# Expert tiles of 256 and 128 slots in an expert's order, weights gathered once per stay of an expert

### What is the reference?

```python
x = layernorm(x + attention(x))                     # 4 x 4096 x 1024, 16 heads
normed = rmsnorm(x) * norm_weight
topk_w, topk_idx = top_k(softmax(normed @ router_weight.T), 2)   # normalized weights
for e in range(8):                                  # HID = 2816
    gate, up = split(normed @ gate_up_weight[e].T)
    out_e = (silu(gate) * up) @ down_weight[e].T
    moe_out = moe_out + combine[..., e, None] * out_e
x = layernorm(x + alpha * moe_out)
```

### What was edited?

- The slots are 16 tiles of 256 (M) and 7 of 128 (S), 4992 in all, in the order M S M, M S M, ..., M M. The routing arithmetic on VectorE gives each expert a run of neighbouring tiles, experts with an odd number of 128-slot blocks first.
- gu has 22 buffers, one per chunk; wd has 11, one per pair of chunks. Where a tile has the same expert as the one before it, its row list holds numbers past the table's end, and the gather, which has a bounds check, skips these rows; the buffer keeps what it holds.
- The bf16 copy and its writing during attention are gone: all gathers read f32 and cast.
- The down projection of a chunk follows the gate and up of the chunk two later, into 2 or 4 PSUM banks that accumulate over the tile; hidden values need 5 small buffers. Gate and up of a chunk share one PSUM bank, of which there are three.
- VectorE empties the down banks at the end of a tile; the first down matmul of the next tile waits for that.
- The routing arithmetic has some 35 more small VectorE operations.

The diff, cut to its core:

```diff
-NBIG, NSML = 8, 7
-TILES = [(512 * i, 512) for i in range(NBIG)] + [(512 * NBIG + 256 * i, 256) for i in range(NSML)]
-RG = 18
-RW = 28
+NM, NS = 16, 7
+SBASE = 256 * NM
+def tile_order():
+    out = []
+    for j in range(NS):
+        out += [("M", 2 * j), ("S", j), ("M", 2 * j + 1)]
+    return out + [("M", i) for i in range(2 * NS, NM)]
+ORDER = tile_order()
+TILES = [(256 * i, 256) if kind == "M" else (SBASE + 128 * i, 128) for kind, i in ORDER]
+NTL = len(TILES)
+NHID = 5
+NSIL = 3
+LAG = 2
-STG = [hc for hc in range(HC) if hc % 11 not in (1, 3, 5, 7, 9)]
...
-    wgub = nc.dram_tensor("wgub", [E * NSTG * 128, 2 * D], BF16, kind="Internal").ap()
-    wdnb = nc.dram_tensor("wdnb", [E * NSTG * 128, D], BF16, kind="Internal").ap()
-    gu = [place(f"gu{i}", [128, 2 * D], BF16) for i in range(RG)]
-    wd = [place(f"wd{i}", [128, D], BF16) for i in range(RW)]
+    gu = [place(f"gu{i}", [128, 2 * D], BF16) for i in range(HC)]
+    wd = [place(f"wd{i}", [128, 2 * D], BF16) for i in range(HC // 2)]
...
+        def gate_up(t, hc):
+            n, g = TILES[t][1], HC * t + hc
+            x, o = xt[t % 2], pb[g % 3]
+            e.wait_ge(l_gu[hc], 16 * (t + 1))
+            if g >= 3:
+                e.wait_ge(v_hid, g - 2)
+            for dc in range(8):
+                e.matmul(o[:, 0:n], gu[hc][:, dc * 128:(dc + 1) * 128],
+                         x[:, dc * n:(dc + 1) * n], start=(dc == 0), stop=(dc == 7))
+            for dc in range(8):
+                m = e.matmul(o[:, 256:256 + n], gu[hc][:, D + dc * 128:D + (dc + 1) * 128],
+                             x[:, dc * n:(dc + 1) * n], start=(dc == 0), stop=(dc == 7))
+            m.then_inc(p_u, 1)
+
+        def down(t, hc):
+            n, g = TILES[t][1], HC * t + hc
+            if hc == 0 and t > 0:
+                e.wait_ge(v_ev, 2 * ROWS0[t])
+            if hc % 2 == 0:
+                e.wait_ge(l_wd[hc // 2], 16 * (t + 1))
+            e.wait_ge(v_hid, g + 1)
             for tq in range(n // 128):
                 for half in range(2):
+                    w0 = hc % 2 * D + half * 512
+                    m = e.matmul(pb[3 + 2 * tq + half][:, :], hid[g % NHID][:, tq * 128:(tq + 1) * 128],
+                                 wd[hc // 2][:, w0:w0 + 512], start=(hc == 0), stop=(hc == HC - 1))
+            m.then_inc(p_d, 1)
+
+        for t, (base, n) in enumerate(TILES):
+            e.wait_ge(v_xt, ROWS0[t + 1])
+            for k in range(HC + LAG):
+                if k < HC:
+                    gate_up(t, k)
...
+                if k >= LAG:
+                    down(t, k - LAG)
...
+        step(e.tensor_tensor_scan(now[:, 1:NTL + 1], okay, txe, -1.0, ALU.mult, ALU.add))
+        step(e.tensor_tensor(used, now[:, 1:NTL + 1], now[:, 0:NTL], ALU.is_equal))
+        step(e.tensor_scalar(at, now[:, 1:NTL + 1], float(HID), None, ALU.mult))
+        step(e.scalar_tensor_tensor(at, used, FAR, at, ALU.mult, ALU.add))
...
-            if staged < 2 * E * NSTG and n % 2 == 1:
-                e.wait_ge(p_pv, n)
-                stage(staged)
-                staged += 1
...
+        far_gu = e.to_reg(E * HID - 1)
+        far_wd = e.to_reg(E * HID // 2 - 1)
+
+        def load_gu(t, hc):
+            if t > 0:
+                e.wait_ge(p_u, HC * (t - 1) + hc + 1)
+            e.indirect_dma_start(out=gu[hc][:, :], out_offset=None, in_=wgu,
+                                 in_offset=bass.IndirectOffsetOnAxis(ap=widx[:, HC * t + hc:HC * t + hc + 1], axis=0),
+                                 bounds_check=far_gu, oob_is_err=False).then_inc(l_gu[hc], 16)
+
+        def load_wd(t, k):
+            if t > 0:
+                e.wait_ge(p_d, HC * (t - 1) + 2 * k + 2)
+            c = HC // 2 * t + k
+            e.indirect_dma_start(out=wd[k][:, :], out_offset=None, in_=wdn,
+                                 in_offset=bass.IndirectOffsetOnAxis(ap=wdix[:, c:c + 1], axis=0),
+                                 bounds_check=far_wd, oob_is_err=False).then_inc(l_wd[k], 16)
```

More of the change, by code:

```diff
@@ L112, in token_index @@
     return np.concatenate([np.arange(128) + 128 * (8 * w + 2 * i + half) for w in range(4) for i in range(4)])
-NBIG, NSML = 8, 7
-TILES = [(512 * i, 512) for i in range(NBIG)] + [(512 * NBIG + 256 * i, 256) for i in range(NSML)]
-SLOTS = 512 * NBIG + 256 * NSML
-ROWS0 = [sum(n // 128 for _, n in TILES[:i]) for i in range(len(TILES) + 1)]
-RG = 18
-RW = 28
-NEV = 3
-TURN_AT = [6, 10, 14, 18]
-STG = [hc for hc in range(HC) if hc % 11 not in (1, 3, 5, 7, 9)]
-NSTG = len(STG)
-C_IOTA, C_TIE, C_THR, C_HC, C_LOW, C_ID2 = 0, 8, 16, 32, 54, 118
-NCST = 120
+NM, NS = 16, 7
+SBASE = 256 * NM
+SLOTS = SBASE + 128 * NS
+def tile_order():
[6 more added lines that the diff above has]
+NTL = len(TILES)
+ROWS0 = [sum(n // 128 for _, n in TILES[:i]) for i in range(NTL + 1)]
+NEV = 3
+NHID = 5
+NSIL = 3
+LAG = 2
+TURN_AT = [6, 14]
+FAR = 1000000.0
+C_IOTA, C_TU, C_TH, C_HC, C_ID2, C_A, C_B, C_C, C_J = 0, 8, 24, 32, 54, 56, 79, 102, 125
+NCST = 148
 def build_nc():
@@ L203, in build_nc @@
         qT.append(place(f"qT{i}", [128, TOK], BF16))
+        oV = (cur[0] + 63) // 64 * 64
         vv.append(place(f"vv{i}", [128, 32 * 384], BF16))
@@ L224, in build_nc @@
     rw = [place_at(f"rw{i}", [128, NT * E], F32, oL + 512 * i) for i in range(8)]
+    tl = [place_at(f"tl{i}", [128, NTL * E], F32, oV + 768 * i) for i in range(2)]
+    tv = [place_at(f"tv{i}", [128, NTL + 1], F32, oV + 1536 + 128 * i) for i in range(5)]
     xhT = [place_at(f"xhT{i}", [128, D], F32, oW + 4096 * i) for i in range(2)]
@@ L227, in build_nc @@
     cur[0] = oY
-    xt = [place(f"xt{i}", [128, 8 * 512], BF16) for i in range(2)]
-    hid = place("hid", [128, HC * 512], BF16)
     oG = (cur[0] + 63) // 64 * 64
-    gu = [place(f"gu{i}", [128, 2 * D], BF16) for i in range(RG)]
-    wd = [place(f"wd{i}", [128, D], BF16) for i in range(RW)]
+    gu = [place(f"gu{i}", [128, 2 * D], BF16) for i in range(HC)]
+    wd = [place(f"wd{i}", [128, 2 * D], BF16) for i in range(HC // 2)]
+    xt = [place(f"xt{i}", [128, 8 * 256], BF16) for i in range(2)]
+    hid = [place(f"hid{i}", [128, 256], BF16) for i in range(NHID)]
+    sil = [place(f"sil{i}", [128, 256], F32) for i in range(NSIL)]
     ev = [place(f"ev{i}", [128, D], F32) for i in range(NEV)]
-    sil = [place(f"sil{i}", [128, 512], F32) for i in range(2)]
     xrow = [place(f"xrow{i}", [128, D], BF16) for i in range(4)]
@@ L277, in build_nc @@
     l_sc = sem("l_sc")
-    l_stg = sem("l_stg")
     l_idb = sem("l_idb")
     l_row = [sem(f"l_row{i}") for i in range(4)]
-    l_gu = [sem(f"l_gu{i}") for i in range(RG)]
-    l_wd = [sem(f"l_wd{i}") for i in range(RW)]
+    l_gu = [sem(f"l_gu{i}") for i in range(HC)]
+    l_wd = [sem(f"l_wd{i}") for i in range(HC // 2)]
     l_ys = [sem(f"l_ys{i}") for i in range(NEV)]
@@ L529, in tensor_program @@
-                    m.then_inc(p_d, 1)
-                    dn += 1
+                    w0 = hc % 2 * D + half * 512
[7 more added lines that the diff above has]
+                    gate_up(t, k)
+                    if t + 1 < NTL and k in TURN_AT[0:TILES[t + 1][1] // 128]:
+                        turn(ROWS0[t + 1] + TURN_AT.index(k))
+                if k >= LAG:
+                    down(t, k - LAG)
@@ L594, in scalar_program @@
         e.activation(rw[1][:, :], rw[0][:, :], AF.Exp).then_inc(a_ue, 1)
-        for i, (base, nn) in enumerate(TILES):
+        for t, (base, nn) in enumerate(TILES):
             for hc in range(HC):
[L598 to L602, removed]
+                g = HC * t + hc
+                e.wait_ge(p_u, g + 1)
+                if g >= NSIL:
+                    e.wait_ge(v_hid, g - NSIL + 1)
+                e.activation(sil[g % NSIL][:, 0:nn], pb[g % 3][:, 0:nn], AF.Silu).then_inc(a_sil, 1)
         for tt in range(NT):
@@ L812, in s8 @@
             return rs[i][:, 0:E]
[L814 to L854, removed]
@@ L864, in vector_program @@
-        step(e.tensor_tensor(slot[:, :], slot[:, :], rank[:, :], ALU.add))
+        blks, prs, odd, key, orank, extra, mst, mend = [s8(i) for i in range(8)]
+        sing, aa, bb, lim = s8(8), s8(9), rs[10][:, 0:8], rs[10][:, 8:16]
+        ksg = rs[11][:, 0:1]
+        sq16 = rw[7].rearrange("p (a b) -> p a b", a=E)
+        sq8 = rw[7][:, 0:64].rearrange("p (a b) -> p a b", a=E)
+        ahead = rw[2][:, 0:64].rearrange("p (a b) -> p a b", a=E)
+        iota8 = cs[:, C_IOTA:C_IOTA + E]
+        step(e.tensor_tensor(sq16, cnt.unsqueeze(2).to_broadcast([128, E, 16]),
+                             cs[:, C_TU:C_TU + 16].unsqueeze(1).to_broadcast([128, E, 16]), ALU.is_ge))
@@ new lines, in vector_program @@
+        step(e.tensor_reduce(blks, sq16, axis=AX.X, op=ALU.add))
+        step(e.tensor_tensor(sq8, cnt.unsqueeze(2).to_broadcast([128, E, 8]),
+                             cs[:, C_TH:C_TH + 8].unsqueeze(1).to_broadcast([128, E, 8]), ALU.is_ge))
+        step(e.tensor_reduce(prs, sq8, axis=AX.X, op=ALU.add))
```

(101 more changed lines are left out.)

60 lines of the change are left out of this document (13 added, 47 removed).

### Where does the old version spend its time?

One profiled execution on the slowest core, in us unless ns is written; L12 is line 12 of the kernel. 1 busy time (PEld: TensorE's weight loads), 2 busy tenths in 40 slices (PEclk: granted clock), 3 DMA queues, 4 the chain that ended last, 5 costly groups with the idle time before them and its releaser, 6 DMA issues.

```text
span 2932.3 us, 39217 instructions; the slowest of 8 cores (2843.3 to 2932.3 us)
## 1 busy us (share of the span) xinstructions
PE 2376.1 (81%) x12778; PEld 1161.6 (40%) x12778; DVE 727.2 (25%) x1441; ACT 892.9 (30%) x1198; POOL 899.6 (31%) x1041
## 2 busy tenths in 40 slices
PE   6889886786988897059999999999997788777730
PEld 4333332322332345024444444444445555555510
DVE  4333231322322444211212112112111111111123
ACT  0576774655678662001101101001011000001124
POOL 2223131222201000543424325225234444445221
PEclk9999997988999897579999999999999988989865
DMA  9999999999942221397859669569688999999568
GB/s 163 198 113 109 114 108 110 106 114 110 109 55 52 87 87 44 146 227 186 193 143 218 160 152 231 144 168 211 143 184 196 210 219 225 216 234 212 133 206 267
DMA packets 147516, 462.17 MB, mean 158 GB/s; under 512 B 18432, under 2 KB 42368, under 8 KB 143104
## 3 DMA queue, kind: packets, MB, share of 16 engines
q0 software_dynamic: 100432, 377.19, 70.4%
q1 hardware_dynamic: 46896, 82.49, 8.5%
HBM read 608.67 MB, written 136.84 MB: 254 GB/s over the span
## 4 chain that ended last, share of the span: by engine, by line
PE 69%; issue 10%; another core or an unknown queue 8%; ACT 6%; DVE 3%; DMA 3%; ACTq 0%; DVEq 0%; POOL 0%; SPq 0%; POOLq 0%
PE pa L527 15%; PE sc L512 14%; PE sc L506 13%; PE pa L372 7%; PE pa L450 6%; PE sc L430 5%; PE pa L382 4%; ACT pt L578 4%; PE pa L417 2%; DMA xr<-xres 2%; PE pa L390 1%; PE pa L407 1%; DMA blkb<-blk 1%; ACT lnS L547 1%
## 5 line engine op out<-in xcount | busy, mean ns | idle before, releaser
L578 ACT ACTIVATE pt<-sc,bnd 128x1024 bf16<-128x1024 f32 (+1 forms) x576 | 588.2, 1065 | 322.9 <-PE sc L430 317.9
L602 ACT ACTIVATE sil<-sc 128x512 f32<-128x512 f32 (+1 forms) x330 | 163.1, 498 | 1336.7 <-PE sc L506 1003.4
L506 PE MATMUL sc<-xt,gu 128*128 128x512 bf16 (+1 forms) x2640 | 516.2, 341 | 60.7 <-issue 34.8
L512 PE MATMUL sc<-xt,gu 128*128 128x512 bf16 (+1 forms) x2640 | 521.1, 341 | 54.5 <-issue 28.6
L527 PE MATMUL pa<-wd,hid 128*128 128x512 bf16 x2024 | 443.8, 380 | 12.8 <-issue 12.8
L890 DVE TENSOR_TENSOR hid<-sil,sc 128x512 bf16<-128x512 f32 (+1 forms) x330 | 185.1, 562 | 845.4 <-PE sc L512 366.8
L512 PEld LDWEIGHTS sc<-xt,gu 128*128 128x128 bf16 x2640 | 266.3, 102 | 256.7 <-issue 68.2
L506 PEld LDWEIGHTS sc<-xt,gu 128*128 128x128 bf16 x2640 | 264.5, 102 | 256.7 <-issue 73.6
L450 PE MATMUL pa<-pt,vv 128*128 128x512 bf16 (+3 forms) x1280 | 350.4, 365 | 7.9 <-DVE pt L735 3.6
L1015 POOL DMA_INDIRECT wd<-wdnb,widxs x180 | 172.6, 959 | 446.0 <-PE pa L527 341.3
L527 PEld LDWEIGHTS pa<-wd,hid 128*128 128x128 bf16 x2024 | 198.3, 98 | 254.5 <-issue 21.1
(11 more groups left out here) (158 smaller groups left out, 1270.3 us busy)
## 6 DMA issues: line engine op xcount, KB each, us to landing
wgub<-wgu POOLq DMA_DIRECT2D x96, 512.0 KB, 57.9
wdnb<-wdn POOLq DMA_DIRECT2D x96, 256.0 KB, 60.0
ys<-ev SPq DMA_DIRECT2D x46, 512.0 KB
xs<-zt SPq DMA_DIRECT2D x1, 11776.0 KB, 245.3
xrow<-xs SPq DMA_DIRECT2D x46, 256.0 KB
xsb<-xw POOLq DMA_DIRECT2D x8, 1024.0 KB, 37.4
xot<-xo SPq DMA_DIRECT2D x16, 512.0 KB, 3.7
xres<-xh SPq DMA_DIRECT2D x16, 512.0 KB, 2.8
```

What stands on the lines that cost most here:

```text
L506: m = e.matmul(pb[g % 2][:, 0:n], gu[g % RG][:, dc * 128:(dc + 1) * 128], x[:, dc * n:(dc + 1) * n], start=(dc == 0), stop=(dc == 7))
L512: m = e.matmul(pb[2 + g % 2][:, 0:n], gu[g % RG][:, D + dc * 128:D + (dc + 1) * 128], x[:, dc * n:(dc + 1) * n], start=(dc == 0), stop=(dc ...
L578: e.activation(pt[n % 3].rearrange("p (h q) -> p h q", h=2)[:, :, 0:w], sc[n % 2].rearrange("p (h q) -> p h q", h=2)[:, :, 0:w], AF.Exp, s ...
L602: e.activation(sil[g % 2][:, 0:nn], pb[g % 2][:, 0:nn], AF.Silu).then_inc(a_sil, 1)
```

### How long did it take before?

| what | value |
| --- | --- |
| time, median of 3 runs (range) | 2910.25 us (2908.6 to 2930.83) |
| span of the profiled execution, slowest core (all cores) | 2932.3 us (2843.3 to 2932.3) |
| that execution's own time | 2930.83 us |
| PE matmul busy | 2376.1 us, 81% |
| PE gate / up / down matmuls of the experts busy | 516.2 / 521.1 / 443.8 us |
| mean of one weight load of 128x128 on PE, gate and up | 102 ns |
| DMA moved | 462.17 MB, q0 (gathers, staging, loads that cast) 377.19 MB in 70.4% of the span |
| staging copies | 96 of 512 KB and 96 of 256 KB |
| HBM read / written | 608.67 / 136.84 MB |
| first gate matmul; last down matmul | 1284.03 us; about 2808 us |

### What did the forecast say?

In the expert stretch TensorE was taken to bound tiles of 512, gathers those of 256; the new stretch was 926 + 231 + 56 + 25 = 1238 us. 2910 - 286 - 45 + 14 = 2593, predicted as 2600 us, range 2540 to 2690.

### Did it help?

The kernel now needs 7.4% less time.

The kernel after takes 2690.0 us (median of 5 runs, 2686.8 to 2758.7) against 2910.25 us: ratio 0.926, 95% interval 0.919 to 0.933. The predicted time was 2600 us, with a range of 2540 to 2690 us: the measured one lies at its upper edge, and by the ratio, 0.926 x 2910.25 = 2695 us, just above it. In the profiled execution of after, cores 0 to 3 had a granted clock of 0.81 for some 780 us (means over the span: 0.86, and 0.90 on cores 4 to 7), so core 4 is read, the slowest core, and core 0 only in stretches where its clock was not lowered.

The account below looks back on a forecast made before the run.

Parts of the forecast that it names:

- Tiles of 256 at 57.9 us each: Expert stretch: TensorE has 16 tiles, each half of the 115.75 us of a tile of 512, 926 us together.
- Tiles of 128 at 33 us: Expert stretch: 7 tiles on TensorE, 29 us each by columns, up to 44 with weight loads; 33 taken, 231 together.
- A change of expert costs 8 us: Expert stretch: load has two tile times, 116 us, and nearly fits; 8 us added for each of seven changes.
- The 104 us for a load: Expert stretch: gathering an expert once, 17.3 MB at the 167 GB/s that f32 loads reached, takes 104 us.
- The first tile 25 us late: Start of the expert stretch: 25 us added for the first expert's load.
- 45 us from staging: Before the experts: without staging, three waits for attention's weights, 60.5 us together, shrink; 45 us counted off.
- 14 us for the routing arithmetic: Routing: some 35 more operations at 0.4 us each add 14 us.
- The strongest way to be slower: Expert stretch: skipped gathers take full time, 23 tiles of 104 us, kernel near 3750 us; slower by over 1% given 0.05.
- The sum: Whole kernel: 2910 - 286 (expert stretch) - 45 (staging) + 14 (routing) = 2593 us.

### Why the gain came, and why the prediction was too fast

**The main cause of the gain.** The kernel takes 220 us less chiefly because an expert's weights are gathered once per stay and the stretch bound by gathers is gone. Before, the last seven tiles held 256 slots each and took about 85 us apiece, 595 us together, with the DMA engines 99% busy; now seven tiles of 128 slots, half the slots, take 366 us on the slowest core. Two things are in this. TensorE's own work in seven tiles of 256 is 7 x 58.3 = 408 us, so 187 of the 595 us were waiting; and half the slots are 7 x (58.3 - 31.7) = 186 us less work. Tiles this small pay only without gathering anew: with every tile gathering its weights, and nothing else changed, the kernel took 3773.8 us in place of 2690, each tile 104 to 109 us. 61 us more come before the experts: there attention's weights had been awaited three times, 60.5 us together, and these waits are gone; with the staging copies written again, 39.9 us of them returned.

**The main cause of the shortfall.** The prediction was 2600 us, the measured time 2690.0. GpSimd needs about 1.3 us for each gather, skipped or not, 43 us for the 33 of a tile. A tile of 128 slots is 31.7 us of work. On the four cores of one die, 4 to 7, TensorE was held up while GpSimd issued these gathers, and the short tile took 50 to 54 us; without the 495 skipped gathers it took 31.7 us and the kernel 2532.1 us, 158 us less.

Point by point, on core 4, the slowest, unless said otherwise:

- *Tiles of 256 at 57.9 us each.* Right: 58.3 us where the expert stays and the clock is full (56 to 60 us on cores 4 to 7; 70.4 us on cores 2 and 3 where the granted clock was 0.81).
- *Tiles of 128 at 33 us, between 29 and 44, since short matmuls might be held by their weight loads.* The step that failed. As work it was right, 31.7 us on the other die. But the estimate counted TensorE alone and put the 33 skipped gathers that GpSimd issues during the tile at nothing. Seven tiles took 366 us instead of 231 on the slowest core: +135 us, more than the whole gap in the stretch of the experts (1355 us instead of 1238).
- *A change of expert costs 8 us, as the load nearly fits in two tile times.* On core 4 the first tile of an expert took 59 to 66 us, over seven changes 24 us more than the 58.3 us of a staying expert, in place of 56. On core 0 it took 65 to 71 us, because GpSimd, 11 us behind after a short tile (on core 1 a tile began at 1582.0 us and the next load at 1593.1), issued the load late: without the skipped gathers this fell to 58.5 us, so the load does fit in two tile times. The 104 us for a load stood: 104 to 109 us where every tile gathered and loads ran without a pause.
- *The first tile 25 us late.* 37 us: 95 us from its first matmul to the next tile.
- *45 us from staging, 14 us for the routing arithmetic.* 61 (the stretch up to the token count) and 7 (the stretch behind it). Another 26 us, not foreseen, came between the first transpose of tile 0's rows and its first gate matmul: 44.1 us before, with four blocks of rows, 18.4 us after, with two. In the trace of the kernel before, on core 1, the third and the fourth block came 19 us late each, while GpSimd issued gathers without a pause (1237.7 to 1268.0 us) and in the 14 us behind that; on core 4 of the same execution, on the other die, all four blocks and the start of the gate took 8.6 us. So a delay on one die alone, at a stretch of gathers issued back to back, stood in the trace of the kernel before already; that it is the same delay is likely, but was not tried.
- *The strongest way to be slower: a skipped gather takes the time of a full one.* It was tied to the wrong resource. On the DMA engines a skipped gather is nearly free (share 0.16 to 0.20 in a short tile, 0.14 in one without them); on GpSimd it costs all of a full one, 996 ns in the mean of full and skipped ones and 996 ns where only full ones were issued. With every gather full the kernel took 3773.8 us, near the 3750 us that this reason would have given. The Trainium skill, "Perfetto Trace Analysis", section "DMA Instruction — SWDGE (GPSIMD)", says that the profiled end of such an instruction is the end of descriptor generation and not of the data movement; this trace agrees, as a gather without data is just as long.
- *The sum.* That it came out only 90 us short is in part luck: against the 135 us stand 32 us less for the changes of expert, and outside the stretch of the experts the time fell by 78 us between the two profiled executions, where 31 were forecast.

Two explanations were excluded. The number of TensorE's instructions: with half the matmuls for gate and up the short tile took 60.9 us. The skipped rows' packets: with 16 rows in place of 128, 24,129 packets of 4 bytes instead of 79,569, it still took 51.3 us. Nor does the short tile wait for its own skipped gathers: with those kept and only the ones issued during it left out, its median was 30.6 to 32.9 us on every core.

Nor need the gathers be skipped ones. In the kernel without skipped gathers GpSimd issues the 33 full gathers of the first tile back to back, on core 4 from 1182.3 to 1225.1 us. Core 4, during and after this:

```profile
core 4: us, PE busy (x) PEld busy (x) DVE busy (x) ACT busy (x) POOL busy (x), PEclk, DMA share, GB/s
1200.00:1229.00 29.00, 4.62 (x13) 1.23 (x12) 0.00 (x0) 1.67 (x2) 19.25 (x20) 0.56 1.03 164
1229.00:1260.00 31.00, 29.96 (x219) 21.81 (x219) 5.98 (x14) 4.49 (x12) 0.00 (x0) 0.92 1.04 174
```

and core 0, on the other die:

```profile
core 0: us, PE busy (x) PEld busy (x) DVE busy (x) ACT busy (x) POOL busy (x), PEclk, DMA share, GB/s
1200.00:1229.00 29.00, 19.31 (x119) 12.86 (x120) 3.12 (x7) 2.30 (x6) 19.05 (x20) 0.82 1.04 170
```

Beside the same gathers core 4 ran 13 matmuls where core 0 ran 119. From 4 us after the last gather was issued it ran 219 in 31 us, although the DMA engines stayed full and these gathers went on landing. On the other cores that show this, in the kernel after and its variants, TensorE came back within some 30 us of the last issue, again with the DMA engines full. So full gathers do it too, and the delay does not last as long as their data is on its way. Whether it ends with the issuing or with something just behind it is not shown. In the first tile it cost nothing, as that tile is paced by its load (100 us on core 4, 105 on core 0).

**What stays open** is by what path GpSimd's issuing holds the other engines. The trace shows the symptom. Core 4 of the kernel after, inside a short tile, ScalarE (start us, us, instruction, idle before and releaser):

```profile
1660.23 0.28 ACT L617 ACTIVATE sil<-sc 128x128 f32<-128x128 f32 x1 [1.84 <-PE sc L519]
1665.99 0.48 ACT L617 ACTIVATE sil<-sc 128x128 f32<-128x128 f32 x2 [5.48 <-remote]
```

and TensorE in the same microseconds:

```profile
1661.26 0.61 PE L519 MATMUL sc<-xt,gu 128*128 128x128 bf16 x8
1662.97 0.38 PE L533 MATMUL sc<-wd,hid 128*128 128x512 bf16 x1 [1.10 <-issue]
...
1664.39 0.33 PE L516 MATMUL sc<-xt,gu 128*128 128x128 bf16 x3 [0.49 <-issue]
1665.11 0.22 PE L516 MATMUL sc<-xt,gu 128*128 128x128 bf16 x1 [0.40 <-issue]
```

The up matmuls (L519) end at 1661.87, and the SiLU that waits for them starts 4.1 us later, together with the next one; in the kernel without skipped gathers the same SiLU comes regularly, 1.3 us apart:

```profile
1594.84 0.28 ACT L617 ACTIVATE sil<-sc 128x128 f32<-128x128 f32 x1 [1.05 <-PE sc L519]
1596.16 0.28 ACT L617 ACTIVATE sil<-sc 128x128 f32<-128x128 f32 x1 [1.05 <-PE sc L519]
```

TensorE even pauses 0.4 to 0.5 us between matmuls of one group of eight, where the kernel has it wait for nothing. So more than one engine is late, on one die and not on the other. Which path they share was not tried. Nor was it tried why it hurts in a tile of 128 and not in one of 256 with the same number of gathers; on core 4 GpSimd issued mostly 5 or 6 gathers without a pause in a short tile and 2 to 4 in one of 256, where it had to wait for TensorE in between.

### What carries over to other kernels?

A gather that skips all its rows is nearly free for the DMA engines and full price for the engine that issues it: count issues per stage, not only bytes, before a stage is made shorter than its issues take (here 43 us against 31.7). Where the decision to load or not can be made ahead, leave the instruction out rather than empty it; else keep such issues out of the shortest stages. (The kernel without skipped gathers knew from the trace of this input at which tiles the expert changes; it is a measurement, not a kernel for any input.) And compare the cores of both dies tile by tile: the same work took 31.7 us on one and 50 to 54 on the other, which no average of one core shows.

### What did the runs show of the hardware that was not expected?

- On the four cores of one die a stretch of back-to-back indirect gathers on GpSimd (1.3 us apart) delayed ScalarE's start by some 4 us after the matmul it waited for and stretched a tile of 31.7 us to 50 to 54 us, while the other die's cores ran the same at 31.7 us at full clock. With full gathers TensorE ran 13 matmuls in 29 us beside them, against 119 on the other die. Where the kernel before ran on the same chip (three chips), the die that showed this was the one that was slower there, cores 4 to 7 on two chips and 0 to 3 on the third, by 35 to 60 us.
- An indirect gather's instruction took GpSimd 996 ns with 128 rows read or skipped, and the mean fell only to 926 ns when two thirds of the gathers had 16 rows. The Trainium skill, "DMA: Bandwidth & Descriptors", section "Anatomy of one DMA — SWDGE (gpsimd) path", says of descriptor generation that many descriptors can be emitted before the incremental cost shows; the 926 ns agree.
- A skipped row still left a packet of 4 bytes, and each gather 16 more: 79,569 of them in after, 8,289 without the skipped gathers, 144 for each of 495.
- With every tile gathering f32 weights that are cast on the way, the DMA engines were full at 176 GB/s over 2000 us (rows and results included), near the 167 GB/s of attention's loads in the kernel before.
